# The high part of the first direct block made on VectorE, and the last tile's direct columns computed and stored last

**Profile.** The page is one execution under the profiler, slowest core; times in us unless marked ns, Lnnn a source line. Parts: engine busy times, 40 slices in busy tenths (PEclk is TensorE's granted clock), DMA queues, the critical chain, the costliest instruction groups (busy, mean ns, idle before and its releaser), DMA issues.

```text
span 347.4 us, 5817 instructions
## 1 busy us (share of the span) xinstructions
PE 342.5 (99%) x1941; PEld 314.6 (91%) x1941; DVE 248.7 (72%) x638; ACT 101.3 (29%) x234; POOL 18.1 (5%) x37
## 2 busy tenths in 40 slices
PE   8999999999999999999999999999999999999996
PEld 7999999999999999998899899899899899889985
DVE  4772399976286799678688777867857957868743
ACT  5661452322222750431212313204123023121200
POOL 3000000010003000101001001001001000100000
PEclk9999999999999999999999999999999999999999
DMA  7961311111010165463054045026116306305103
GB/s 215 346 231 60 86 40 60 62 68 39 22 60 2 60 162 192 146 249 122 26 208 161 0 181 215 0 104 234 57 32 242 121 26 248 122 24 192 53 0 121
DMA packets 17327, 39.87 MB, mean 115 GB/s; under 512 B 2595, under 2 KB 8995, under 8 KB 17316
## 3 DMA queue, kind: packets, MB, share of 16 engines
q1 hardware_dynamic: 17172, 39.66, 32.7%
q10 hardware_dynamic: 144, 0.07, 0.1%
HBM read 29.92 MB, written 10.63 MB: 117 GB/s over the span
## 4 chain that ended last, share of the span: by engine, by line
PE 98%; DVE 1%; issue 0%
PE ps L888 40%; PE ps L841 22%; PE ps L878 13%; PE ps L829 11%; PE ps L904 7%; PE ps L898 3%; PE ps L810 1%; PE ps L924 1%; DVE o_sb L797 0%; PE ps L855 0%; PE ps L912 0%; DVE warm L584 0%
## 5 line engine op out<-in xcount | busy, mean ns | idle before, releaser
L841 PE MATMUL ps<-wf,wc_hl 128*128 128x460 f32 (+1 forms) x432 | 76.4, 338 | 0.0
L841 PEld LDWEIGHTS ps<-wf,wc_hl 128*128 128x128 f32 x432 | 70.2, 188 | 5.9
L888 PE MATMUL ps<-g_pair,xs 128*128 128x460 f32 x288 | 67.2, 372 | 0.0
L888 PEld LDWEIGHTS ps<-g_pair,xs 128*128 128x128 f32 x288 | 52.4, 188 | 5.5
L878 PE MATMUL ps<-gd,xs 128*128 128x256 f32 x384 | 47.8, 282 | 0.0
L878 PEld LDWEIGHTS ps<-gd,xs 128*128 128x128 f32 x384 | 47.2, 188 | 0.3
L888 PE MATMUL ps<-g_pair,xs_s 128*128 128x460 f32 x192 | 44.9, 371 | 0.0
L797 DVE TENSOR_TENSOR o_sb<-ps,o_sb 128x460 f32<-128x460 f32 (+1 forms) x48 | 23.8, 514 | 22.2 <-PE ps L904 21.8
L829 PE MATMUL ps<-wf,wc_hl 128*128 128x460 f32 (+1 forms) x216 | 38.9, 343 | 0.0
L888 PEld LDWEIGHTS ps<-g_pair,xs_s 128*128 128x128 f32 x192 | 35.5, 188 | 3.8
L829 PEld LDWEIGHTS ps<-wf,wc_hl 128*128 128x128 f32 x216 | 35.8, 193 | 3.3 <-ACT wf L284 0.3
(11 more groups left out here) (90 smaller groups left out, 327.6 us busy)
## 6 DMA issues: line engine op xcount, KB each, us to landing
x_raw<-xT SPq DMA_DIRECT2D x16, 512.0 KB, 3.4
o_sb<-xr SPq DMA_DIRECT2D x16, 512.0 KB, 3.9
out<-o_sb SPq DMA_DIRECT2D x14, 512.0 KB, 2.7
wf_raw<-wf SPq DMA_DIRECT2D x6, 580.0 KB, 6.2
wc_raw<-wc SPq DMA_DIRECT2D x5, 512.0 KB, 3.3
c_st<-p_dram SPq DMA_DIRECT2D x21, 72.5 KB, 2.2
p_dram<-p_hl SPq DMA_DIRECT2D x2, 580.0 KB, 9.1
wf_raw<-wc SPq DMA_DIRECT2D x8, 128.0 KB, 3.5
```

The costliest lines, as they stand in the source:

```text
L841: ins = pe.matmul(ps[NB * odd + b][:, 0:width(b)], wc_hl[odd][:, a, k * P:(k + 1) * P], wfb[b][:, m, k, :], start=(k == 0 and i == 0), sto ...
L888: ins = pe.matmul(half_sums(bank), tokens(kind, a)[:, j * P:(j + 1) * P], operand(weight, j, m), start=(start and j == 0 and n == 0), stop ...
```

**Starting point.**

- median of 3 runs: 349.64 us (349.38 to 349.86)
- the profiled execution's own time: 349.22 us
- its span: 347.4 us
- TensorE matmul (PE) busy: 342.5 us, 99%
- TensorE weight load (PEld) busy: 314.6 us, 91%
- VectorE (DVE) busy: 248.7 us, 72%
- ScalarE (ACT) busy: 101.3 us, 29%
- chain that ended last: PE 98%, DVE 1%, issue 0%

**Computes.**

```python
def cond(x, weight, bias, lora_a_weights, lora_b_weights, scaling_factors, adapter_id):
    base = jnp.einsum('bsi,oi->bso', x, weight) + bias
    low = jnp.einsum('bsi,bri->bsr', x, lora_a_weights[adapter_id])
    delta = jnp.einsum('bsr,bor->bso', low, lora_b_weights[adapter_id])
    return base + scaling_factors[adapter_id][:, None, None] * delta

def ffn(x, gate_w, base_w, base_b, lora_A, lora_B):
    weights, selected = jax.lax.top_k(jnp.einsum('bsd,ed->bse', x, gate_w), 2)
    weights = jax.nn.softmax(weights, axis=2)
    result = jnp.einsum('bsd,od->bso', x, base_w) + base_b
    w_full = jnp.sum(jax.nn.one_hot(selected, 8) * weights[..., None], axis=2)
    low = jnp.einsum('bsd,erd->ebsr', x, lora_A)
    return result + 2.0 * jnp.einsum('ebsr,eor,bse->bso', low, lora_B, w_full)

return x + ffn(cond(x, ...), ...)
```

**Modification.** Three things change. VectorE, not ScalarE, makes the high part of block 0 of k tile 0, with a semaphore of its own (`s_dhi`); the other counts move down by one (`high_count`). TensorE runs six warm-up matmuls in place of seven. In the last tile of the last batch the order of the regions is block 2, block 1, direct columns; VectorE adds block 1 in two halves of 230 columns; the tile is stored in four pieces, pieces 3 and 5 of the list `LAST` from ScalarE's queue and the others from SyncE's.

```diff
--- before.py
+++ after.py
@@ -30,7 +30,7 @@
 PASSES_FIRST = [(HI, HI), (LO, HI), (HI, LO)]
 SCALING = 2.0
 
-WARM_UP = 7
+WARM_UP = 6
 NEG = -3.0e38
 
 
@@ -174,6 +174,7 @@
         s_whi = sem("first_weights_high")
+        s_dhi = sem("first_direct_block_high")
         s_wlo = sem("first_weights_low")
@@ -229,6 +230,10 @@
         s_o = [sem(f"output_slot_holds_x{h}") for h in range(2)]
         s_store = [sem(f"output_stored{h}") for h in range(2)]
 
+        def high_count(k, n):
+
+            return KPARTS * k + n - (k > 0 or n > 3)
+
         def as_f32(ap):
             return ap.bitcast(F32)
 
@@ -285,6 +290,17 @@
 
         def split_low(dve, out, raw, high):
             return dve.tensor_tensor(out, raw, as_f32(high), ALU.subtract)
+
+
+
+        cut = OUTS[1][0] + HALF // 2
+        LAST = [(0, OUTS[0]), (0, OUTS[1]), (0, OUTS[2]), (1, OUTS[2]), (1, (OUTS[1][0], cut)), (1, (cut, OUTS[1][1])),
+                (1, OUTS[0])]
+
+        def store_piece(engine, n):
+            h, (lo, hi) = LAST[n]
+            engine.wait_ge(s_free, STAGE_A + FINALS * (B - 1) + n + 1)
+            engine.dma_start(out[TILES - TPB + h, :, lo:hi], o_sb[:, h, lo:hi]).then_inc(s_store[h], 16)
 
         block = ctx.enter_context(nc.Block())
 
@@ -375,12 +391,10 @@
                     load_residual(TPB * b + TPB + h, h)
 
 
-            for n, (h, piece) in enumerate([(h, piece) for h in range(2) for piece in range(NB)]):
-                lo, hi = OUTS[piece]
-                sp.wait_ge(s_free, STAGE_A + FINALS * (B - 1) + n + 1)
-                sp.dma_start(out[TILES - TPB + h, :, lo:hi], o_sb[:, h, lo:hi]).then_inc(s_store[h], 16)
+            for n in (0, 1, 2, 4, 6):
+                store_piece(sp, n)
             for h in range(2):
-                sp.wait_ge(s_store[h], 16 * (B - 1 + NB))
+                sp.wait_ge(s_store[h], 16 * (B - 1 + NB + h))
 
         @block.gpsimd
         def _(pool):
@@ -442,6 +456,8 @@
                            raw[:, W:W + 2 * P].rearrange("p (m i) -> p m i", m=2)).then_inc(s_whi, 1)
                 split_high(act, wc_hl[0][:, HI, k * P:(k + 1) * P], raw[:, W + 2 * P:W + NSPLIT]).then_inc(s_whi, 1)
                 for b, (lo, hi) in enumerate(BLOCKS):
+                    if (k, b) == (0, 0):
+                        continue
                     if k < PIECEWISE:
                         act.wait_ge(s_wk[k][1 + b], 16)
                     split_high(act, wfb[b][:, HI, k, :], raw[:, lo:hi]).then_inc(s_whi, 1)
@@ -578,6 +594,8 @@
             with act.Fori(1, B - 1) as b:
                 batch(b)
             batch(B - 1, last=True)
+            for n in (3, 5):
+                store_piece(act, n)
 
         @block.vector
         def _(dve):
@@ -597,14 +615,20 @@
 
             for k in range(KT):
                 raw = wf_raw[:, k % RAW_SLOTS, :]
-                dve.wait_ge(s_whi, KPARTS * k + 1)
+                if k == 0:
+                    dve.wait_ge(s_wk[0][1], 16)
+                    dve.tensor_copy(wfb[0][:, HI, 0, :], raw[:, 0:DIRECT]).then_inc(s_dhi, 1)
+                dve.wait_ge(s_whi, high_count(k, 1))
                 split_low(dve, wc0_hl[:, :, LO, k, :], raw[:, W:W + 2 * P].rearrange("p (m i) -> p m i", m=2),
                           wc0_hl[:, :, HI, k, :]).then_inc(s_wlo, 1)
-                dve.wait_ge(s_whi, KPARTS * k + 2)
+                dve.wait_ge(s_whi, high_count(k, 2))
                 split_low(dve, wc_hl[0][:, LO, k * P:(k + 1) * P], raw[:, W + 2 * P:W + NSPLIT],
                           wc_hl[0][:, HI, k * P:(k + 1) * P]).then_inc(s_wlo, 1)
                 for b, (lo, hi) in enumerate(BLOCKS):
-                    dve.wait_ge(s_whi, KPARTS * k + 3 + b)
+                    if (k, b) == (0, 0):
+                        dve.wait_ge(s_dhi, 1)
+                    else:
+                        dve.wait_ge(s_whi, high_count(k, 3 + b))
                     split_low(dve, wfb[b][:, LO, k, :], raw[:, lo:hi], wfb[b][:, HI, k, :]).then_inc(s_wlo, 1)
                 if k == 3:
 
@@ -792,8 +816,12 @@
                 finals = [(o[0][0], ps[D_BANK[0]][:, R + EG:GD]), (o[0][1], half_sums(BANK_A)),
                           (o[0][2], half_sums(BANK_D)), (o[1][0], ps[D_BANK[1]][:, R + EG:GD]),
                           (o[1][1], half_sums(BANK_C)), (o[1][2], half_sums(BANK_B))]
+                if last:
+                    halves = [slice(0, HALF // 2), slice(HALF // 2, HALF)]
+                    finals[3:] = [finals[5]] + [(o[1][1][:, c], half_sums(BANK_C)[:, c]) for c in halves] + [finals[3]]
                 for n, (slot, sums) in enumerate(finals):
-                    dve.wait_ge(s_out, FINALS * b + n + 1)
+
+                    dve.wait_ge(s_out, FINALS * b + n + 1 - (last and n > 4))
                     dve.tensor_tensor(slot, sums, slot, ALU.add).then_inc(s_free, 1)
 
             dve.wait_ge(s_const, 3)
@@ -817,7 +845,8 @@
                     order = [(0, (0, 2)), (1, (0,)), (2, (0,)), (0, (1,)), (2, (1,)), (1, (1,)), (1, (2,)), (2, (2,))]
                 for b, tiles in order:
                     if k == 0:
-                        pe.wait_ge(s_whi, 3 + b)
+                        pe.wait_ge(s_whi, 2 + b)
+                        pe.wait_ge(s_dhi, 1)
                     for i, (a, m) in enumerate(PASSES_FIRST):
                         if k == 0 and a == LO:
                             pe.wait_ge(s_wlo, 2)
@@ -900,13 +929,13 @@
             def expert_products(h, pieces):
 
                 for n, (a, m) in enumerate(PASSES):
-                    for piece, sums in pieces:
-                        ins = pe.matmul(sums, lw_hl[:, h, a, :], lbf_hl[:, m, slice(*OUTS[piece])], start=False,
-                                        stop=(n == 2), skip_group_check=True)
+                    for (lo, hi), sums in pieces:
+                        ins = pe.matmul(sums, lw_hl[:, h, a, :], lbf_hl[:, m, lo:hi], start=False, stop=(n == 2),
+                                        skip_group_check=True)
                         if n == 2:
                             ins.then_inc(s_out, 1)
 
-            def batch(b):
+            def batch(b, last=False):
                 def transpose_stack(h):
                     pe.wait_ge(s_tlo, TPB * b + h + 1)
                     pe.matmul(ps[T_BANK][0:STACK, 0:P], s_tok[:, 0:STACK], ident[:], start=True, stop=True).then_inc(s_tr, 1)
@@ -953,13 +982,19 @@
                 pe.wait_ge(s_lbl, 1)
                 for h, (first_half, second_half) in enumerate([(BANK_A, BANK_D), (BANK_C, BANK_B)]):
 
-                    expert_products(h, [(0, ps[D_BANK[h]][:, R + EG:GD]), (1, half_sums(first_half))])
-                    expert_products(h, [(2, half_sums(second_half))])
+                    if last and h:
+
+                        expert_products(h, [(OUTS[2], half_sums(second_half))])
+                        expert_products(h, [(OUTS[1], half_sums(first_half))])
+                        expert_products(h, [(OUTS[0], ps[D_BANK[h]][:, R + EG:GD])])
+                        continue
+                    expert_products(h, [(OUTS[0], ps[D_BANK[h]][:, R + EG:GD]), (OUTS[1], half_sums(first_half))])
+                    expert_products(h, [(OUTS[2], half_sums(second_half))])
 
             pe.wait_ge(s_blo, NB)
             with pe.Fori(0, B - 1) as b:
                 batch(b)
-            batch(B - 1)
+            batch(B - 1, last=True)
 
 
 # ---- launch: one core; the host lays data out (transposes and packs) ----
```

**Forecast.** The prediction took TensorE, busy 99% of the span, to bound the kernel, so only its start and end could move. It summed 349.64 - 0.2 (start) - 0.3 (end, net) = 349.1 us, range 348.6 to 349.8 us.

**Effect.** New time over old: 1.0019, so close to no change.

The changed kernel took 350.00 us, median of 22 runs (349.54 to 351.05); the kernel before, in the same rounds, took 349.28 us, median of 22 (348.61 to 350.09). The ratio is 1.0019, interval 1.0013 to 1.0026: slower by 0.45 to 0.9 us. The profiled execution took 350.01 us with a span of 348.2 us, against 347.4 us. TensorE was busy for 342.2 us, as good as unchanged, and the extra 0.8 us are at the two ends: VectorE's first closing addition begins 0.13 us later (341.74 us, against 341.61), and from there to the end of the span it takes 0.66 us longer.

A forecast was written before the change was run, and what follows sets the result against it.

The forecast's parts named there:

- the price of the cut: End: adding block one in two 230-column halves costs VectorE 0.16 us, at 0.40 us per half; additions end near 344.8 us.
- a landing takes 1.6 to 2.5 us: End: the time from a store's issue to its landing, read from the kernel before and used for the new stores.
- The second term of the end: End: the last store shrinks from 460 columns to 104; 182 KB less at 370 GB/s gains 0.5 us.
- Two queues: End: two queues share the issues of the last tile's stores; counted beside the smaller last store, without its own size.
- The start: First weight load: VectorE makes the direct block's high part beside ScalarE, releasing TensorE near 4.1 us, not 4.40; 0.2 us expected.
- block one is the next limit: Start: block one isn't there before about 5.9 us, so block zero's matmuls, begun 0.3 us earlier, end about then.
- The other side: Slower outcome, 350.1 us: 0.16 us and some 0.3 us at the start are added; chance of slower 0.05.
- a stall in block zero: Start, slower outcome: VectorE's copy, waiting for its block, holds back the low parts and TensorE stalls; some 0.3 us.
- small stores that land no sooner than large ones: End, slower outcome: the small last store brings no earlier landing, so the split's 0.16 us is added.

**Why the prediction was wrong.**

**The main cause.** The change made the kernel 0.19% slower (interval 0.13% to 0.26%, some 0.7 us) because it cut one 460-column addition and store of the last tile into two of 230. In the two experiments that part it from the rest, the new order without the cut took 349.14 us and the old order with such a cut took 349.86 us, beside 349.39 us for the kernel before. The forecast had been 349.1 us, within 348.6 to 349.8; the time came out at 350.0, outside. Its base, a median of three, was 349.64 us, and the 22 runs of the kernel before gave 349.28; so a gain of 0.5 us was forecast and a loss of 0.7 us came.

**The step that failed: the price of the cut.** The prediction charged it with 0.16 us, the fixed part of one more addition on VectorE. For VectorE alone that was enough: with the 230-column pieces at 0.40 us, its closing work ended at 344.67 us, and at 344.64 us before. But the end of the kernel is not VectorE's. It is the landing of the last store, and the prediction took "a landing takes 1.6 to 2.5 us" from the kernel before as if it held for any set of stores. With seven stores the last landing took 3.1 us in the changed kernel, and 3.4 us with the change's new end on the front of the kernel before, though that last store holds only 104 columns; before, the last store took 2.3 us. The extra time is not in moving bytes: from VectorE's first closing addition to the end of the last packet it took 4.75 us before and 4.72 us after. The gap from there to the end of the span, 1.1 us before, was 1.8 us after. It was 0.9 to 1.4 us in all four profiles with six stores and 1.7 to 2.1 us in all four with seven; the new order without the cut had 0.9 us, the old order with one 1.7 us. The lateness begins with the second half of the cut piece: in the changed kernel that store took 2.9 us, and the small one landed 0.3 us behind it.

Why it costs was not shown. The cut puts 256 rows of 920 bytes in the place of 128 rows of 1840, adds 16 packets of 4 bytes, and puts a boundary between two stores inside a row of the output, at another address. No run parts these, and none cuts the store and leaves the addition whole; but with the cut in the old order the closing additions took 3.09 us together, against 3.02 us, so the addition can hold little of the loss. The Trainium skill, page DMA: Bandwidth & Descriptors, section Queues, rings and completion order, says that the increment of a store's semaphore lands only after every earlier write of that DMA engine, across its queues. By that rule a small store behind large ones waits for them all; the trace agrees in so far as the 104-column store took 1.6 us alone at the start of the drain and 3.1 us at its end. It does not by itself say why the cut costs; with six stores the same small one landed in 2.0 us.

**The second term of the end: a small last store.** The prediction expected 0.5 us from a last store of 104 columns rather than 460, 182 KB less at 370 GB/s. With the new order and no cut, the kernel's median was 0.25 us below that of the kernel before (ratio 0.9990, interval 0.9979 to 1.0000). So the sign may hold, but the reason given does not. All orders store the same 1.05 MB, and the DMA engines were already busy 99% of the microsecond behind VectorE's last addition, so what the last store no longer carries has to be moved just before it. From the first closing addition to the last packet it took 4.63 us with the small store last and 4.75 us before: 0.1 us, not 0.5. Behind the last packet it took 0.9 us, against 1.1 to 1.4 us in the three profiles of the old order without a cut; whether that is the small store's doing or their scatter isn't shown. The cut, 0.7 us between the two medians, took more than that away.

**Two queues.** "Two queues share the issues" was counted on the good side. With the new end on the front of the kernel before, all seven stores on one queue took 349.93 us and two queues 350.08 us: no gain and no loss that can be measured. The Trainium skill, same page, section Issuing engines are not separate DMA queues, says that issuing from several engines saves only the sequencers' time. The traces agree: with one queue the last issue began at 345.5 us, 0.8 us after the last addition began, and with two at 344.7 us, 0.3 us after it; from VectorE's first closing addition to the end of the span it took 6.7 us with one and 6.5 to 6.8 us with two.

**The start.** The prediction had TensorE released near 4.1 us, since VectorE would copy the direct block beside ScalarE's parts, and took 0.2 us for it. It missed that the block itself isn't there earlier. By the trace's semaphore records it had landed at 3.88 us in the kernel before, where ScalarE started on it at 3.96 us, so a second engine could win 0.1 us at most by starting sooner. The copy, ready since 1.5 us, could start only at 3.96 us in the changed kernel (landed at 3.93) and at 4.08 us with the new front and the old end (landed at 4.05). In the other runs with the old front ScalarE started on the block between 3.87 and 4.07 us. What is left is 0.09 us of a faster copy: the first weight load came at 4.37 and 4.48 us with the new front and between 4.31 and 4.51 us with the old one. The new front with the old end took 349.61 us beside 349.54 us (ratio 0.9997, interval 0.9987 to 1.0008).

The prediction was right that block one is the next limit, in the profile of the changed kernel, where TensorE waited 0.5 us for it; but there its data came at 5.6 us instead of 5.3 us. That is not the new front's doing as far as the runs show: with the new front and the old end it came at 5.2 us and TensorE did not wait, and in one profile on the old front, with the new end, TensorE waited 0.4 us for it. Its landing lay anywhere from 4.6 to 5.6 us in the eight profiles, and no cause for that was shown. The new front may cost or give 0.1 or 0.2 us in the median; the runs can't tell.

**The other side.** The way to a slower kernel that was named had two parts, a stall in block zero and small stores that land no sooner than large ones. The time it gave, 350.1 us, was near the truth by luck: the first part never showed, and the second is not the mechanism, as the small store behind uncut ones landed in 2.0 us. Being slower had been given 5%, and it came by a way that was not named.

**What to carry to other kernels.**

The end of a kernel is the last landing, not the last instruction: price a split of its last stores by the landing, and measure it, rather than by the engine's fixed cost and the bytes. While the DMA engines are busy all the time with what was issued before, a smaller last store does not shorten the drain by its missing bytes; all of them have to go. Here the smallest piece last, uncut, gave 0.25 us by the median, in an interval that reaches to nothing, and with a cut for its sake the kernel lost 0.7 us. Before an engine is relieved of a task to start another one sooner, look whether the data of the task is there: if the engine starts on it at its landing, a second engine starts no earlier.

**What the runs showed that was not expected.**

**TensorE's first weight loads differ from run to run.** The granted clock reads 1.00 in every stretch until TensorE's work is done, yet single weight loads take either about 333 or 188 ns, and the time of the change from one to the other moved between about 4.4 us and about 7.2 us, with the same front or another. Weight loads from 4.2 to 9 us, first with the change's new end and then with the new order but no cut, both on the front of the kernel before (count, busy us, mean ns, idle):

```profile
L848 PEld LDWEIGHTS ps<-wf,wc_hl 128*128 128x128 f32 x25 | 4.1, 188 | 0.9 <-ACT wf L288 0.6
```

```profile
L845 PEld LDWEIGHTS ps<-wf,wc_hl 128*128 128x128 f32 x21 | 4.4, 267 | 0.6 <-ACT wf L288 0.4
```

The first got 25 loads done, the second 21, and at the first bias product in the middle the first stood at 114.18 us and the second at 115.03 us. The other profiles lie between or level with the second. In the order of the change from slow to fast loads, those on the old front stood there at 114.18 us (change near 4.4 us), 114.44 (5.9, the kernel before), 114.50 (6.0, six warm-ups only), 114.87 (6.8), 115.03 (7.1) and 115.03 (7.2). The new front with the old end, 114.92 us with the change near 6.9 us, falls into that row where an old front would; so in this profile at least the new front moved TensorE by less than 0.1 us. The kernel after changed near 5.0 us, earlier than the kernel before, and yet was 0.12 us behind it: it is the one whose block one landed latest. The trace's first record of the granted clock stands at the change in each profile (5.94 us in the kernel before, 4.97 us in the one after), and what was granted ahead of it is not recorded; that the two durations belong to the two levels, 1.2 and 2.4 GHz, is an inference from this. The Trainium skill, page TensorE: Matmul & The Clock Gate, section Part 1, says that the number of matmuls at the lower level varies between runs of the same kernel; the trace agrees, with 0.85 us between the extremes. This is as much as the whole change is worth, so single profiles are to be compared by stretches, as by the time from the first closing addition to the end here, and whole times only over many runs.
